# Two key tiles of an attention step: tile by tile, or all scores with all maxima and then the weighted sums of both tiles

## The chip, the cores and the metric

One Trainium2 chip, all 8 of its cores. Each core takes one of the eight batches and all the weights, and no core talks to another. The time is in device microseconds (us) and is that of the slowest core. TensorE is called PE here, VectorE DVE, ScalarE ACT, GpSimd POOL and SyncE SP, as in the profile.

## What is computed

Two transformer blocks on `x` (512 tokens x 256, 16 heads of 16) with a context of 1601 tokens. Cut to what matters:

```
xn  = rmsnorm(x);  kv = rmsnorm(ctx)
x   = xn + attention(xn, kv) @ wo.T + bo                 # stage "L0":    512 queries, 1601 keys
h   = layernorm(x)
x   = x + attention(h, h, causal mask) @ ow.T + ob       # stage "self":  512 queries,  512 keys
h   = layernorm(x)
x   = x + attention(h, ctx) @ cow.T + cob                # stage "cross": 512 queries, 1601 keys
h   = layernorm(x)
x   = x + gelu(h @ fc1.T + b1) @ fc2.T + b2
attention: softmax(q k^T * scale) v, per head, with the exact row maximum taken off before exp
```

## The kernel before

**Tiling.** A stage handles the 512 queries in two halves of 256 and the 16 heads in two groups of 8. A half and a group make a unit (12 in all), and a unit has two passes of 4 heads: passes 0 to 7 are L0, 8 to 15 self, 16 to 23 cross. The 1601 keys are 13 tiles of 128 (the last has 65 rows), and a pass walks over them in steps of `ST = 2` tiles. A pass of L0 or cross thus has 7 steps, 0 to 6, and its step 6 has one tile.

**What a step does.** For each tile, `pair_scores` (L1585) multiplies keys by queries: 4 matmuls of 256 columns that fill 2 of the 4 score banks of PSUM. ACT takes the exponential of each bank (L1393, 4 in a full step) into one of two buffers `probs`. `weighted_sums` (L1667) multiplies the exponentials of the step before by the values, 4 heads a tile, each as two records, and adds them up in the one bank `o_ps`.

**Maxima.** The row maximum that comes off the scores of a pass has to be known before the pass starts. So while PE does one pass, it also makes the plain scores of a pass ahead (`make_maxima`, L1635: one matmul of about 400 columns an item, 32 items a pass), and DVE reduces each to a column of `part_max` (L1178). An item's matmul goes to one of `MB = 3` banks, in turn, and has to wait until DVE has reduced what was there three items earlier. `timeline()` deals the items out: 5 to each step (6 in a few), 2 to the step with one tile. A step's items are cut in four by

```
def cut(slot, i, n=4):
    some = slot.maxima
    return some[-(-len(some) * i // n):-(-len(some) * (i + 1) // n)]
```

which makes 2, 1, 1 and 1 of five. DVE walks over the four cuts in the same order, with small operations between the items: once a pass it folds the maxima of a finished pass (three small operations), and then a job `max` on PE (L1788) transposes them.

**Jobs.** Behind the last matmul of a step come the step's jobs, if any, on PE, and the engines that read them: `sums` (L1772, four transposes of a unit's summed output, in step 1 of the next unit), `oT`, `out` (L1749), `hT`, `q`, `k`, key and value projections, parts of the first MLP matmul (L1757). Before `sums`, ACT copies `o_ps` out (L1427, `move_sums`, after the four exponentials of a unit's first step), and PE may not start the next unit's weighted sums before that copy is done. The list `mids` of a slot holds jobs for the middle of a step. It is filled in the self stage alone.

**Order.** Each engine runs its instructions in the order written. Engines wait for one another by semaphores: a score bank for its exponential, a weighted sum for the exponentials of its tile, a maximum's matmul for its bank. The two score banks of a tile become free with the exponentials of the same tile of the step before.

**How many steps.** In L0 and cross together there are 112 steps. 80 of them have five or six maxima: 12 of these have the job `max`, 6 are a unit's second step with `sums` (before them the unit's sum has to be copied out), 15 have another job, and 47 have none. 12 steps have one tile and two maxima, and 20 have no maxima; 9 of the last have a long job.

Of the kernel before, what the change touches and what calls it, by code (L numbers as in the profile page):

```python
# [392 lines left out]
def build(nc, a, out):  # L393
    ctx = ExitStack()
    with ctx:
# [112 lines left out]
        def keys(st):  # L508
            return {L0: keys_l0, SELF: keys_self, CROSS: keys_cross}[st]

        def values(st):
            return values_self if st is SELF else values_ctx
# [33 lines left out]
        for slot in slots:  # L546
            if slot.step:
                one, i = slot.step
# [7 lines left out]
            if slot.prev:  # L556
                one, i = slot.prev
# [6 lines left out]
            for job in slot.jobs():  # L564
# [4 lines left out]
                if job.split:  # L569
                    job.ring = "t" if job.kind != "key" else "x" if job.st is CROSS else "c"  # L570
                    i = ring_use[job.ring] % ring_size[job.ring]
# [32 lines left out]
        def the(kind, st, half=None):  # L604
            return jobs[kind, st, half][0]
# [81 lines left out]
        def cut(slot, i, n=4):  # L687
            some = slot.maxima
            if slot.max_late:
                return some if i == n - 1 else []  # L690
            return some[-(-len(some) * i // n):-(-len(some) * (i + 1) // n)]

        def bank(use):
            return psum[:, use.bank]
# [5 lines left out]
        with nc.Block() as block:  # L700
# [867 lines left out]
            def _(pe):  # L1568
# [45 lines left out]
                def make_maxima(some, times=1):  # L1614

                    for item in some:
                        unit, st = item.of.unit, item.of.st
                        if item is item.of.maxima[0]:
                            pe.wait_ge(*q_at[unit.n])
                        j, qt = item.of.head(item.j), item.qt  # L1620
                        c0, cw = st.chunks[item.chunk]
                        if st is SELF and item is item.of.maxima[0]:
                            pe.wait_ge(*self_key_at[unit.g, item.of.part])
                        for k0, k1 in key_pieces[st, unit.g] if st is not SELF else ():

                            if k0 <= c0 < k1 and (st, unit.g, k0) not in loaded:
                                loaded.add((st, unit.g, k0))
                                pe.wait_ge(*key_at[st, unit.g, k0])
                        use = item.use
                        if use.before:  # L1630
                            pe.wait_ge(*use.before)
                        if st is not SELF:
                            b, e = divmod(j, NPAR)
                            for _ in range(times):
                                mm = nc.tensor.matmul(bank(use)[:, 0:cw], queries_h[e * PW:e * PW + KP, unit.slot, b, qt * P:(qt + 1) * P],  # L1635
                                                      keys(st)[e * PW:e * PW + KP, unit.g * GH // NPAR + b, c0:c0 + cw], start=True, stop=True,
                                                      tile_position=(e * PW, 0))
                            mm.then_inc(use.full[0], 1)
                            continue
                        nc.tensor.matmul(bank(use)[:, 0:cw], queries[0:PR, unit.slot, j, qt * P:(qt + 1) * P],  # L1640
                                         keys(st)[0:PR, unit.g * GH + j, c0:c0 + cw], start=True, stop=True).then_inc(use.full[0], 1)

                def weighted_sums(one, i, which=range(ST)):
                    unit, st, of, part = one.unit, one.st, slot_of[one.n, i], one.part
                    tiles = one.tiles(i)

                    for c, use in enumerate(of.uses):
                        if c // TB in which:
                            pe.wait_ge(*(of.pooled[c][1] if c in of.pooled else use.read))
                    if i == 0 and part == 0 and 0 in which:  # L1650
                        if unit.n:

                            pe.wait_ge(*o_at[unit.n - 1])
                        if st is CROSS and unit.half == 0 and unit.g == 0:
                            pe.wait_ge(*jobs["value", CROSS, None][-1].biased_at)
                        if st is SELF and unit.half == 0 and unit.g == 0:

                            pe.wait_ge(*the("v", L0, 1).biased_at)
                    for k in which:
                        if k >= len(tiles):  # L1660
                            continue
                        t = tiles[k]
                        r = st.rows[t]
                        for j in range(PH):

                            p = k * PH + (j if st is SELF else j % NPAR * PB + j // NPAR)
                            last = nc.tensor.matmul(o_ps[32 * j:32 * j + VH, part * HQ:(part + 1) * HQ], values(st)[0:r, unit.g, t, one.head(j), :],  # L1667
                                                    probs[0:r, of.n % NP, p * HQ:(p + 1) * HQ], start=t == 0 and part == 0,
                                                    stop=t == st.KT - 1, tile_position=(0, 32 * j), skip_group_check=True)
                    if len(tiles) - 1 in which:  # L1670
                        last.then_inc(pv_done.sem, 1)
# [119 lines left out]
                for slot in slots:  # L1791
                    if slot.step:

                        one, i = slot.step
                        if one is PASSES[0] and i == 0:
                            pe.wait_ge(consts_set, 5)
                            pe.wait_ge(l0_ones, 16 * NPAR)
                        if one is first_self and i == 0:
                            pe.wait_ge(self_ones, 16)
                        if one.st is CROSS and one.half == 0 and one.part == 0 and i == 0:  # L1800
                            pe.wait_ge(cross_ones[one.unit.g], 16 * NPAR)
                    if slot.step and slot.step[0].st is not SELF:
                        for k in range(ST):
                            if k < len(slot.step[0].tiles(slot.step[1])):
                                pair_scores(slot, k)
                            make_maxima(cut(slot, 2 * k))
                            if slot.prev:
                                weighted_sums(*slot.prev, which=(k,))
                            if k == 0:
                                for job in slot.mids:  # L1810
                                    work(job)
                            make_maxima(cut(slot, 2 * k + 1))
                    elif slot.step:
                        for c in range(len(slot.uses)):
                            scores(slot, c)
                            if c == 0:
                                make_maxima(cut(slot, 0))
                            if c == 2:
                                make_maxima(cut(slot, 1))
                                for job in slot.mids:  # L1820
                                    work(job)
                        make_maxima(cut(slot, 2))
                        if slot.prev:
                            weighted_sums(*slot.prev)
                        make_maxima(cut(slot, 3))
                    else:
                        if slot.prev:
                            weighted_sums(*slot.prev)
                        make_maxima(slot.maxima, slot.times)
                    for job in slot.late():  # L1830
                        work(job)
# [40 lines left out]
```

## Time and profile before

| | us |
|---|---|
| three timed runs, median (lowest to highest) | 576.88 (575.52 to 621.49) |
| the profiled execution, its own time | 567.24 |
| its span on the slowest core (core 5 of 8) | 565.4 |
| spans of the eight cores | 553.1 to 565.4 |
| mean granted clock of TensorE, by core | 0.936 to 0.957 |
| busy on core 5: PE, DVE, ACT | 497.5, 392.2, 369.2 |

The profiled execution is one of its own, 9.6 us below the median of the runs, and 1.8 us of its time lie outside of the span. The granted clock is the share of TensorE's full clock of 2.4 GHz over the span; at any moment it is either 2.4 or 1.2 GHz. Matmuls of one engine overlap in the records, so PE's busy time is no measure of how close it is to its peak. The first scores start at 70.1 us, the scores of the self stage start between 265.6 and 342.1, and the last scores of cross start at 532.0.

### The profile page before, as it was taken

Reading aid. Unit: us, or ns where it says so; the run is one execution under the profiler, and the core shown is the slowest. Engines: PE = TensorE matmul, PEld = TensorE weight load, DVE = VectorE, ACT = ScalarE, POOL = GpSimd, SP = SyncE. Lnnn points to the kernel's source line nnn. Section 1 sums busy time; section 2 is a strip of 40 time slices with the busy share of each in tenths; the row PEclk is TensorE's granted clock in tenths of the full one; section 3 lists DMA queues with packets and bytes.
Section 4 is the critical chain, followed back from the end, with each engine's and each line's share of the span. In section 5 each row is a group of like instructions: output and inputs, shape, how many; then the busy total and the mean of one; then the engine's idle time right before and its main releaser. Section 6 shows DMA issues by size and latency. Waiting matters only on the chain. (4 is left out here: it accounts for less than half of the span.)

```text
span 565.4 us, 11422 instructions; the slowest of 8 cores (553.1 to 565.4 us)
## 1 busy us (share of the span) xinstructions
PE 497.5 (88%) x4133; PEld 231.3 (41%) x4133; DVE 392.2 (69%) x959; ACT 369.2 (65%) x651; POOL 108.6 (19%) x126
## 2 busy tenths in 40 slices
PE   3688999999999978997889788898989999988898
PEld 2553333343333433572344343333333333334376
DVE  3546788989999822338999838798658979981120
ACT  2641188978889777440878473287567979977822
POOL 5200030100780000051555442201000000010010
PEclk9998699999999999996999799899578979999999
DMA  7056743108100013244132010091010000000000
GB/s 209 14 143 118 100 140 86 31 1 223 46 3 1 1 30 90 68 112 103 44 63 46 2 49 0 9 197 37 1 46 4 2 1 1 2 2 1 1 20 19
DMA packets 30162, 29.23 MB, mean 52 GB/s; under 512 B 5252, under 2 KB 26741, under 8 KB 30101
## 3 DMA queue, kind: packets, MB, share of 16 engines
q1 hardware_dynamic: 28861, 27.73, 20.9%
q10 hardware_dynamic: 1248, 0.79, 0.6%
q8 instruction: 34, 0.56, 0.4%
q14 instruction: 19, 0.16, 0.1%
HBM read 21.71 MB, written 6.42 MB: 50 GB/s over the span
## 5 line engine op out<-in xcount | busy, mean ns | idle before, releaser
L1178 DVE TENSOR_REDUCE part_max<-psum 128x1 f32<-128x401 f32 (+1 forms) x512 | 257.8, 564 | 37.3 <-PE psum L1635 36.6
L1393 ACT ACTIVATE probs<-psum,score_scale 128x512 f32<-128x512 f32 (+1 forms) x416 | 252.9, 691 | 47.0 <-PE psum L1585 45.2
L1667 PE MATMUL psum<-probs,values_ctx 128*17 128x256 f32 (+1 forms) x1664 | 136.8, 402 | 5.5 <-ACT o_sum L1427 3.1
L1635 PE MATMUL psum<-keys_cross,queries 48*128 48x401 f16 (+1 forms) x265 | 77.2, 364 | 6.9 <-DVE part_max L1178 4.2
L1635 PE MATMUL psum<-keys_l,queries 48*128 48x401 f16 (+1 forms) x256 | 74.5, 350 | 6.0 <-DVE part_max L1178 2.4
L1585 PE MATMUL psum<-queries,keys_cross 50*128 50x256 f16 (+1 forms) x416 | 55.1, 291 | 2.4 <-ACT probs L1393 1.2
L1585 PE MATMUL psum<-queries,keys_l 50*128 50x256 f16 (+1 forms) x416 | 50.2, 273 | 3.6 <-ACT probs L1393 2.3
L1002 POOL TENSOR_TENSOR t_rstd<-t_spread,neg_half 128x2 f32<-128x2 f32 x6 | 4.2, 708 | 240.5 <-DVE t_spread L1289 240.5
L1667 PEld LDWEIGHTS psum<-probs,values_ctx 128*17 128x17 f32 (+1 forms) x1664 | 28.4, 96 | 53.7 <-issue 46.1
L1635 PEld LDWEIGHTS psum<-keys_cross,queries 48*128 48x128 f16 x265 | 22.6, 97 | 66.4 <-DVE part_max L1178 38.2
L976 POOL TENSOR_TENSOR probs<-probs,masks 128x512 f32<-128x512 f32 x32 | 40.7, 1273 | 44.4 <-ACT probs L1399 44.4
L1176 DVE CUSTOM_DVE_ANT_0 junk<-psum,masks 128x512 bf16<-128x512 f32 x64 | 41.5, 680 | 7.9 <-PE psum L1640 7.9
L1635 PEld LDWEIGHTS psum<-keys_l,queries 48*128 48x128 f16 x256 | 21.6, 93 | 61.4 <-DVE part_max L1178 45.1
L1490 ACT ACTIVATE values_ctx<-psum 128x256 f32<-128x256 f32 (+1 forms) x26 | 10.0, 384 | 44.9 <-PE psum L1725 44.9
L1399 ACT ACTIVATE probs<-psum 128x512 f32<-128x512 f32 x32 | 19.1, 598 | 23.1 <-PE psum L1604 22.3
L1640 PE MATMUL psum<-keys_self,queries 96*128 96x512 bf16 x64 | 26.4, 426 | 2.1 <-DVE part_max L1176 2.0
L1585 PEld LDWEIGHTS psum<-queries,keys_cross 50*128 50x128 f16 (+1 forms) x416 | 19.1, 98 | 16.8 <-issue 11.8
L1585 PEld LDWEIGHTS psum<-queries,keys_l 50*128 50x128 f16 (+1 forms) x416 | 18.1, 96 | 18.3 <-issue 12.5
L1604 PE MATMUL psum<-queries,keys_self 99*128 99x256 bf16 x128 | 24.9, 280 | 0.0
L1390 ACT ACTIVATE probs<-psum 128x512 f32<-128x512 f32 x32 | 19.2, 599 | 2.4 <-PE psum L1610 2.2
L1372 ACT ACTIVATE probs<-probs 128x512 f32<-128x512 f32 x32 | 20.2, 632 | 0.4 <-POOL probs L976 0.4
L1667 PE MATMUL psum<-probs,values_self 128*17 128x256 f32 x256 | 17.8, 397 | 0.7 <-ACT probs L1372 0.5
(153 smaller groups left out, 540.3 us busy)
## 6 DMA issues: line engine op xcount, KB each, us to landing
keys_cross<-k_parts_cross SPq DMA_DIRECT2D x12, 200.1 KB, 4.8
masks<-in_L_xattn_fc_w SPq DMA_DIRECT2D x2, 1024.0 KB, 13.5
keys_cross<-in_ctx_T SPq DMA_DIRECT2D x2, 800.5 KB, 7.4
probs<-in_ctx SPq DMA_DIRECT2D x3, 512.0 KB, 9.4
queries<-q_parts_self SPq DMA_DIRECT2D x24, 64.0 KB, 2.3
k_parts_L<-mask_parts SPq DMA_DIRECT2D x6, 200.5 KB, 4.3
k_parts_cross<-keys_self SPq DMA_DIRECT2D x6, 200.5 KB, 2.9
keys_l<-k_parts_L SPq DMA_DIRECT2D x6, 200.1 KB, 7.1
```

The costliest lines, as they stand in the source:

```text
L976: nc.gpsimd.tensor_tensor(dst, dst, m.unsqueeze(1).broadcast_to([P, HB, HQ]), ALU.add).then_inc(pool_masked.sem, 1)
L1176: op = nc.vector.tensor_tensor_reduce(junk[:, use.bank - SB, 0:cw], bank(use)[:, 0:cw], m, 1.0, LOWEST, ALU.add, ALU.max, dst)
L1178: op = nc.vector.tensor_reduce(dst, bank(use)[:, 0:cw], AX.X, ALU.max)
L1372: nc.scalar.activation(e, e, ACT.Exp).then_inc(late_exp.sem, 1)
L1390: nc.scalar.activation(weights_of(c), bank(use)[0:rows_of(c)], ACT.Exp).then_inc(use.read[0], 1)
L1393: nc.scalar.activation(weights_of(c), bank(use)[0:r], ACT.Exp, scale=score_scale[0:r, SC[one.st]:SC[one.st] + 1]).then_inc(use.read[0], 1)
L1399: nc.scalar.activation(weights_of(c), bank(use)[0:rows_of(c)], ACT.Copy).then_inc(use.read[0], 1)
L1585: mm = nc.tensor.matmul(bank(use)[0:r, b * HQ:(b + 1) * HQ], keys(st)[e * PW:e * PW + KM, unit.g * GH // NPAR + j, t * P:t * P + r], queri ...
L1604: mm = nc.tensor.matmul(bank(use)[0:r, k * HQ:(k + 1) * HQ], keys(st)[0:PR + NPART, unit.g * GH + j, t * P:t * P + r], queries[0:PR + NPAR ...
L1635: mm = nc.tensor.matmul(bank(use)[:, 0:cw], queries_h[e * PW:e * PW + KP, unit.slot, b, qt * P:(qt + 1) * P], keys(st)[e * PW:e * PW + KP, ...
L1640: nc.tensor.matmul(bank(use)[:, 0:cw], queries[0:PR, unit.slot, j, qt * P:(qt + 1) * P], keys(st)[0:PR, unit.g * GH + j, c0:c0 + cw], star ...
L1667: last = nc.tensor.matmul(o_ps[32 * j:32 * j + VH, part * HQ:(part + 1) * HQ], values(st)[0:r, unit.g, t, one.head(j), :], probs[0:r, of.n ...
```

## The change

In the steps of L0 and cross, PE's instructions are put in another order. Before, a step goes: scores of tile 0, two maxima, weighted sums of tile 0 of the step before, one maximum; then scores of tile 1, one maximum, weighted sums of tile 1, one maximum. After, it goes: scores of tile 0, three maxima, scores of tile 1, two maxima, and then the weighted sums of both tiles. No instruction is added or taken away, no buffer changes, and no other engine's program changes. In the self stage, and in the slots without a step, the order stays.

```diff
                         for k in range(ST):
                             if k < len(slot.step[0].tiles(slot.step[1])):
                                 pair_scores(slot, k)
-                            make_maxima(cut(slot, 2 * k))
-                            if slot.prev:
-                                weighted_sums(*slot.prev, which=(k,))
-                            if k == 0:
-                                for job in slot.mids:
-                                    work(job)
-                            make_maxima(cut(slot, 2 * k + 1))
+                            for i in (2 * k, 2 * k + 1):
+                                make_maxima(cut(slot, i))
+                        for job in slot.mids:
+                            work(job)
+                        if slot.prev:
+                            weighted_sums(*slot.prev)
```

## Rows read from the trace of the kernel before

In the rows in order of time the columns are the start in us, the length in us, engine, line, operation, output<-inputs, shapes, count, and in brackets the engine's idle time before it with what ended it. PEld is the load of a matmul's stationary operand. In the rows by stretch they are the stretch and its length, then the busy time and the count of PE, PEld, DVE, ACT and POOL, the granted clock, the share of the DMA engines and GB/s.

**Rows 1.** The page: busy time by engine (section 1), costliest groups of instructions (section 5)
```profile
PE 497.5 (88%) x4133; PEld 231.3 (41%) x4133; DVE 392.2 (69%) x959; ACT 369.2 (65%) x651; POOL 108.6 (19%) x126
...
L1178 DVE TENSOR_REDUCE part_max<-psum 128x1 f32<-128x401 f32 (+1 forms) x512 | 257.8, 564 | 37.3 <-PE psum L1635 36.6
L1393 ACT ACTIVATE probs<-psum,score_scale 128x512 f32<-128x512 f32 (+1 forms) x416 | 252.9, 691 | 47.0 <-PE psum L1585 45.2
```

**Rows 2.** Busy time by stretch: first and second stage of pair scores
```profile
64.10:226.60 162.50, 152.31 (x1560) 61.32 (x1560) 127.72 (x291) 133.12 (x229) 33.51 (x38) 0.98 0.23 60
...
366.00:533.00 167.00, 156.30 (x1538) 58.94 (x1538) 122.51 (x277) 131.57 (x220) 4.59 (x5) 0.90 0.12 26
```

**Rows 3.** Instructions in order of time: first scores of eight successive steps, one pass
```profile
440.24 0.40 PE L1585 MATMUL psum<-queries,keys_cross 50*128 50x256 f16 x4
...
442.89 0.45 PE L1585 MATMUL psum<-queries,keys_cross 50*128 50x256 f16 x3
...
445.31 0.45 PE L1585 MATMUL psum<-queries,keys_cross 50*128 50x256 f16 x3
...
447.71 0.45 PE L1585 MATMUL psum<-queries,keys_cross 50*128 50x256 f16 x3
...
450.73 0.39 PE L1585 MATMUL psum<-queries,keys_cross 50*128 50x256 f16 x4
...
453.05 0.45 PE L1585 MATMUL psum<-queries,keys_cross 50*65 50x256 f16 x3
...
454.94 0.39 PE L1585 MATMUL psum<-queries,keys_cross 50*128 50x256 f16 x4
...
456.84 0.40 PE L1585 MATMUL psum<-queries,keys_cross 50*128 50x256 f16 x4
```

**Rows 4.** Instructions in order of time: inside two steps, maxima and weighted sums
```profile
443.41 0.09 PEld L1635 LDWEIGHTS psum<-keys_cross,queries 48*128 48x128 f16 x1 [0.25 <-DVE part_max L1178]
...
443.69 0.13 PEld L1667 LDWEIGHTS psum<-probs,values_ctx 128*17 128x17 f32 x8 [0.18 <-issue]
...
444.24 0.09 PEld L1635 LDWEIGHTS psum<-keys_cross,queries 48*128 48x128 f16 x1 [0.42 <-DVE part_max L1178]
...
455.17 0.33 PE L1635 MATMUL psum<-keys_cross,queries 48*128 48x398 f16 x2
...
455.43 2.43 ACT L1393 ACTIVATE probs<-psum,score_scale 128x512 f32<-128x512 f32 x4 [0.57 <-PE psum L1585]
...
455.54 3.46 DVE L1178 TENSOR_REDUCE part_max<-psum 128x1 f32<-128x398 f32 x7 [0.47 <-PE psum L1635]
...
456.00 0.34 PE L1635 MATMUL psum<-keys_cross,queries 48*128 48x398 f16 x1
...
456.64 0.09 PEld L1635 LDWEIGHTS psum<-keys_cross,queries 48*128 48x128 f16 x1 [0.37 <-DVE part_max L1178]
```

**Rows 5.** Instructions in order of time: weighted sums of two tiles, masked stage
```profile
290.61 1.06 PE L1667 MATMUL psum<-probs,values_self 128*17 128x256 f32 x16
...
291.60 0.10 PEld L1640 LDWEIGHTS psum<-keys_self,queries 96*128 96x128 bf16 x1 [0.42 <-issue]
```

**Rows 6.** Instructions in order of time: second step of a new unit
```profile
149.24 0.40 PE L1585 MATMUL psum<-queries,keys_l 50*128 50x256 f16 x4
...
150.89 0.62 PE L1667 MATMUL psum<-probs,values_ctx 128*17 128x256 f32 x8 [0.54 <-ACT o_sum L1427]
...
152.77 0.66 PE L1772 MATMUL psum<-ident,o_sum 128*128 128x128 f32 x4
...
153.36 0.39 PE L1585 MATMUL psum<-queries,keys_l 50*128 50x256 f16 x4
```

**Rows 7.** In order of time: the sums after a copy; then two stretches' busy time
```profile
458.49 0.62 PE L1667 MATMUL psum<-probs,values_ctx 128*17 128x256 f32 x8 [0.54 <-ACT o_sum L1427]
...
524.00:532.00 8.00, 7.31 (x80) 3.05 (x80) 0.88 (x2) 6.88 (x13) 0.00 (x0) 1.00 0.01 2
...
460.00:468.00 8.00, 8.00 (x68) 2.75 (x62) 5.49 (x13) 4.78 (x9) 0.00 (x0) 0.62 0.01 2
```

## The prediction

> **What bounds the kernel now.** I read the page first. PE is busy 497.5 us of 565.4, but DVE's reductions (512 of 564 ns) and ACT's exponentials (416) fill the same time [rows 1]. So the second view is the busy time by stretch: in the two stages that the change touches, 162.5 and 167.0 us long, PE, DVE and ACT are busy 152.3, 127.7, 133.1 and 156.3, 122.5, 131.6 us [rows 2]. Three engines are close together, and averages can't tell which one a step waits for. The third view is one pass in order of time. The first scores of its steps stand at 440.24, 442.89, 445.31, 447.71, 450.73, 453.05, 454.94 and 456.84 [rows 3]. So steps 1 to 6 of the pass take 2.65, 2.42, 2.40, 3.02 (with the job `max`), 2.32 and 1.89 us (one tile), and the first step of the next pass 1.90: 16.60 us for seven.
>
> What sets 2.41? In a step DVE has five reductions. Seven of them ran in 3.46 us without a pause, 0.49 each [rows 4], so five are 2.47 by that row, and slightly less by the steps themselves. ACT has four exponentials in 2.43 [rows 4]. PE, where it waits for nobody, goes from scores by two maxima and weighted sums to the next matmul in 456.00 - 454.94 = 1.06 us [rows 4]; a step of two such halves would be about 2.1. So **DVE and ACT set the step, and PE has about 0.3 us to spare**. PE spends them waiting for a bank of maxima, at 443.41 and 456.64 [rows 4].
>
> **The change in steps with five maxima.** Nothing is added; what counts is when the fourth and fifth maximum may start. There are three banks, so the fourth waits for the first reduction and the fifth for the second. Before, weighted sums lie between the maxima (0.55 us each, 444.24 - 443.69 [rows 4]), DVE reduces meanwhile, and when PE comes to the next maximum its bank is nearly free. After, all five stand together in front of the weighted sums. I build the new step from its first scores at time 0:
>
> - The first maximum starts at 0.23 (455.17 - 454.94), DVE 0.37 later (455.54) [rows 3, 4]: 0.60.
> - A maximum may start 0.61 after the start of the reduction it waits for: the second reduction began at 455.54 + 0.49 = 456.03, and the fifth maximum's load got through at 456.64 [rows 4]. So the fourth starts at 1.21, and the fifth a reduction later, at 1.70. The scores of tile 1 fit in front of the fourth.
> - Weighted sums start 0.28 after the last maximum (443.69 - 443.41 [rows 4]): 1.98.
> - The weighted sums of two tiles in one go stand in the self stage: from 290.61 to the next load at 291.60 [rows 5], 0.99, against 2 x 0.55. So the next step's first scores start at **2.97**.
>
> The last three reductions end at about 3.1, and their successors arrive at 2.97 + 0.60 = 3.57. So DVE idles about half a us in each step, once at its end, and can't work ahead: five items in a burst need five banks. That is the new loop: PE fills three banks, waits for DVE twice, and then DVE waits while PE does its weighted sums. Behind the waiting maximum stand PE's other maximum, both weighted sums and the next scores, and so ACT, whose four exponentials (2.43) now fit with half a us to spare.
>
> Other waits that move: the scores of tile 1 wait for the last exponential of the step before, now without weighted sums in front of them. The exponentials start 0.49 after the first scores (455.43 - 454.94 [rows 3, 4]) and end at 2.92. The scores of tile 1 can come no earlier than 2.97 + 0.6, so this wait costs nothing. In steps without maxima, with ACT the bound, the same wait does come to bear. Scores of tile 1, the two weighted sums and the next scores then need about 0.3 + 0.99 + 0.49 = 1.8 us plus the signal's way, before ACT has done with two more pairs (2.43). Covered, at nothing; if the cover went, some tenths in each of 11 steps.
>
> **The sum**, step kind by step kind.
>
> - Steps 1, 2, 3 and 5 of an ordinary pass: 4 x 2.97 = 11.88, before 2.65 + 2.42 + 2.40 + 2.32 = 9.79.
> - Step 4, with `max`: it costs 3.02 - 2.41 = 0.61 more than its neighbours now. DVE's three small operations would fall partly into its new idle time. Between nothing and 0.61 I take 0.2, nearer to nothing since the idle half us takes most of them: 3.17, before 3.02.
> - Step 6, one tile and two maxima: no bank to wait for. 0.23 + 0.28 + 0.99 = 1.50 with one maximum, at most 1.89 as now; with a second maximum behind the first, 1.67.
> - Step 0 has the weighted sums of one tile only: 2.97 - (0.99 - 0.55) = 2.53, before 1.90.
>
> An ordinary pass takes 19.25 after and 16.60 before: **+2.65**. Of the fourteen passes with maxima 8 are such: 21.2.
>
> - In 4 more, step 1 is the second of a unit, and there PE waits for ACT's copy in front of the weighted sums: from 149.24 to 153.36, 4.12 us with the transposes of `sums` (152.77 to 153.36, 0.59) [rows 6]. In the new order the sums come at 1.98, past the copy: four exponentials and the copy end near 2.92 + 0.6 after step 0's first scores, that is 1.0 after step 1's. The step is then 2.97 + 0.59 = 3.56. In place of +0.32 it gives -0.56: each pass +1.77, and 7.1 together.
> - Passes 6 and 22 have maxima in steps 0 to 3: 0.63 - 0.56 + 0.55 + 0.57 = 1.2, both 2.4.
> - 15 steps have another job. It lengthens both kernels by itself, but before it also let DVE catch up, so that PE's own 2.1 and not 2.41 came next: +0.3 each, 4.6. Behind the three `out` jobs DVE has its layer norm between the reductions; between 0 and 1 us each, say 0.5: 1.5.
> - 9 steps without maxima and with a long job are PE's alone: weighted sums in one go save 2 x 0.55 - 0.99 = 0.1, and one change of kind less another 0.1. -1.8.
>
> The sum is 21.2 + 7.1 + 2.4 + 4.6 + 1.5 - 1.8 = **+35.0 us**. The profiled execution would go from 567.2 to 602.2. The runs lie higher, median 576.9: I add there and predict **612 us**. If each wait for a bank is 0.1 shorter than I take it, 160 of them take 16 us off. So my forecast's own range is 596 to 628.
>
> **Rivals.**
>
> *The clock falls more often.* PE does nothing for some 0.6 us in each loaded step. In 524 to 532, busy 7.31 of 8.00, PE had the full clock; in 460 to 468, busy all the time, a mean of 0.62, having waited 0.54 for the copy just before, at 458.49 [rows 7]; the same wait at 150.89 [rows 6] was followed by a first scores record of unchanged length. Rows for both outcomes, then. At 1.2 GHz the weighted sums, scores and maxima double; a step that waits in between grows from 2.97 to some 4.2 (0.99, 0.23, 0.28 doubled: 1.5 more, less what the waits hide). If a further 60 us of the two stages ran so, 20 steps would add 25 us: about 637. Chance 0.14. The Trainium skill, "TensorE: Matmul & The Clock Gate", section "A second HAM failure mode: psum-queue depth-cycling", tells of a kernel that cycled through PSUM banks, idled briefly between groups of matmuls, and so swung between the two clocks. That is the pattern which this change would make here; by that rule this rival, not my sum, would be the likeliest.
>
> *The waits are largely absorbed.* Should maxima and scores in the same half of the array overlap, or the loop slip so that banks are free when asked for, a clean step costs 0.2 more and not 0.55: about 590. Against it: the wait at 456.64 exists already with only two maxima behind one weighted sum. 0.08.
>
> *No change within 2%* (565.3 to 588.4; about what a measurement of this kernel can tell from none): the low clock of cross (0.90 against 0.98 in L0 [rows 2]) hides PE's order, and gains at unit ends pay the rest. 0.04.
>
> *Faster.* The one mechanism is fewer changes of kind on PE with no bank ever late. Then loaded steps stay at 2.41, the six unit ends go from 4.12 to 3.0 (-6.7), the one-tile steps give 12 x -0.22 = -2.6 and the long-job steps -1.8: -11, about 565. It decides from the point at which three banks are enough for the items between two weighted sums, four at most with the overlap; there are five. 0.03.
>
> **How the numbers follow.** The forecast has 0.71, the clock 0.14, absorbed 0.08, none 0.04, faster 0.03. The range 592 to 642 takes in the forecast's own, most of the clock's and half of the absorbed case. Faster by over 2% 0.02; within 2% 0.06, with a part of the absorbed case; slower by over 2% 0.92.
>
> **What would show it.** Clean steps of 2.9 to 3.0 us. PE's loads of maxima waiting for DVE twice in each, 0.3 us apiece. DVE with a gap of about 0.5 a step behind the fifth reduction, released by PE. ACT idle as much, its waits for scores up from 45 us to over 80. The wait of weighted sums for the copy gone at unit ends. Self stage and MLP unchanged. I'd be wrong if clean steps stay under 2.7, if a step's bound is an exponential, or if most of the added time lies in stretches of low clock.

## The result, and the profile after

The kernel after takes 627.58 us (median of 4 runs, 626.77 to 640.61), the kernel before 576.2 beside it. In some executions of either kernel the cores of one die show a lower clock and the time is some per cent longer; ratios are taken without those. The ratio is **1.104, with an interval of 1.098 to 1.110**: slower, some 59 us on 568. I had predicted 612 in a range of 592 to 642. The time lies in the range, and the step is the one forecast; but about half of the added time has a cause that I had kept out of the sum.

The page after, busy time by engine and the costliest groups (columns as in [rows 1]):

```profile
PE 537.6 (86%) x4133; PEld 256.6 (41%) x4133; DVE 395.3 (63%) x959; ACT 368.2 (59%) x651; POOL 108.6 (17%) x126
...
L1393 ACT ACTIVATE probs<-psum,score_scale 128x512 f32<-128x512 f32 (+1 forms) x416 | 252.3, 691 | 102.2 <-PE psum L1585 101.3
L1178 DVE TENSOR_REDUCE part_max<-psum 128x1 f32<-128x401 f32 (+1 forms) x512 | 258.9, 567 | 69.5 <-PE psum L1635 68.6
```

ACT waited 45.2 us for scores before and 101.3 now; DVE waited 36.6 us for maxima and 68.6 now [rows 1]. PE is busy longer with the same 4133 matmuls, which points to its clock. The busy time by stretch shows where (columns as in [rows 2]; the stages are L0, self and cross):

```profile
70.00:271.00 201.00, 182.13 (x1557) 76.04 (x1559) 126.69 (x284) 133.21 (x227) 33.51 (x38) 0.80 0.19 49
309.00:385.00 76.00, 64.57 (x500) 32.31 (x497) 63.08 (x179) 53.88 (x103) 41.38 (x33) 0.95 0.17 38
408.00:592.00 184.00, 162.08 (x1529) 67.18 (x1529) 123.53 (x278) 130.98 (x221) 4.61 (x5) 0.88 0.11 23
```

The same stretches of before, from the first scores to the same ends, are 161 us long at a clock of 0.99, 78 at 0.94 and 169 at 0.90 (close to those of [rows 2]). The first of them:

```profile
70.00:231.00 161.00, 149.63 (x1571) 59.48 (x1571) 123.75 (x283) 135.09 (x230) 33.51 (x38) 0.99 0.22 60
```

Self, which the change leaves alone, stays; L0 goes from 161 to 201 us and cross from 169 to 184. So the stages with the new order carry the loss, and L0 has lost its clock as well. (In cross the clock was low before already.) By these shares, 80 us of L0 now ran at 1.2 GHz against 3, and 44 us of cross against 34.

**A step at full clock.** After, in order of time, in the pass of cross that follows the one of [rows 3], from its fourth step on:

```profile
518.23 0.39 PE L1585 MATMUL psum<-queries,keys_cross 50*128 50x256 f16 x4
...
518.71 2.42 ACT L1393 ACTIVATE probs<-psum,score_scale 128x512 f32<-128x512 f32 x4 [0.64 <-PE psum L1585]
...
518.83 2.49 DVE L1178 TENSOR_REDUCE part_max<-psum 128x1 f32<-128x401 f32 x5 [0.48 <-PE psum L1635]
519.46 0.09 PEld L1635 LDWEIGHTS psum<-keys_cross,queries 48*128 48x128 f16 x1 [0.56 <-DVE part_max L1178]
...
519.93 0.09 PEld L1635 LDWEIGHTS psum<-keys_cross,queries 48*128 48x128 f16 x1 [0.39 <-DVE part_max L1178]
...
520.21 1.06 PE L1667 MATMUL psum<-probs,values_ctx 128*17 128x256 f32 x16
...
521.20 0.39 PE L1585 MATMUL psum<-queries,keys_cross 50*128 50x256 f16 x4
...
524.28 0.39 PE L1585 MATMUL psum<-queries,keys_cross 50*128 50x256 f16 x4
...
527.25 0.41 PE L1585 MATMUL psum<-queries,keys_cross 50*65 50x256 f16 x4
...
528.75 0.39 PE L1585 MATMUL psum<-queries,keys_cross 50*128 50x256 f16 x4
...
531.29 0.39 PE L1585 MATMUL psum<-queries,keys_cross 50*128 50x256 f16 x4
```

From the scores at 518.23 DVE starts 0.60 later; the load of the fourth maximum gets through 1.23 after the scores and that of the fifth 1.70 after, having waited 0.56 and 0.39; the weighted sums start at 1.98 and take 0.99; the next scores stand at 2.97. DVE had idled 0.48 before its five reductions, behind the maxima, and ACT 0.64 behind the scores. The steps of this pass are 2.97, 3.08 (with `max`), 2.97, 1.50 (one tile) and 2.54.

**A step at half clock.** First the busy time of a stretch of L0, after:

```profile
204.00:212.00 8.00, 8.00 (x54) 2.74 (x54) 5.18 (x11) 4.84 (x8) 0.00 (x0) 0.50 0.00 0
```

Then two successive first scores in it, in order of time:

```profile
203.85 0.61 PE L1585 MATMUL psum<-queries,keys_l 50*128 50x256 f16 x4
...
208.22 0.61 PE L1585 MATMUL psum<-queries,keys_l 50*128 50x256 f16 x4
```

PE is busy throughout, and the step takes 4.37 us against 2.97.

**A unit's second step** of after, its first scores, its weighted sums and the first scores behind it (core 0, the same step of L0 as in [rows 6]):

```profile
174.32 0.39 PE L1585 MATMUL psum<-queries,keys_l 50*128 50x256 f16 x4
...
176.31 1.06 PE L1667 MATMUL psum<-probs,values_ctx 128*17 128x256 f32 x16
...
177.88 0.39 PE L1585 MATMUL psum<-queries,keys_l 50*128 50x256 f16 x4
```

3.56 us, with no wait for the copy in front of the sums; before 4.12. In passes 6 and 22 the same step had been short already, 3.45, and is 3.56 too.

**Steps without maxima**, after, in the last pass of cross, in order of time; the brackets hold PE's idle time ahead and what ended it:

```profile
575.10 0.40 PE L1585 MATMUL psum<-queries,keys_cross 50*128 50x256 f16 x4 [0.73 <-DVE keys_self L1267]
...
577.03 0.40 PE L1585 MATMUL psum<-queries,keys_cross 50*128 50x256 f16 x4 [0.65 <-ACT probs L1393]
```

Here the scores of tile 1 wait 0.73 for DVE to have emptied the bank of the job (again at 581.39), and 0.65 and, at 585.76, 0.69 for an exponential, with no sums in front of them. Before, the sums of tile 0 stood there, and the same waits were 0.18 for DVE and 0.21 to 0.37 for an exponential.

### The profile page after: what moved, and what is told of

It is laid out like the page before. It is cut to its first block and busy times, and to the rows that moved or that the text cites. A ratio compares the mean times of both kernels' runs of the same rounds, so it can differ in the third digit from the quotient of the medians.

```text
span 624.7 us, 11422 instructions; the slowest of 8 cores (602.5 to 624.7 us)
## 1 busy us (share of the span) xinstructions
PE 537.6 (86%) x4133; PEld 256.6 (41%) x4133; DVE 395.3 (63%) x959; ACT 368.2 (59%) x651; POOL 108.6 (17%) x126
## 5 line engine op out<-in xcount | busy, mean ns | idle before, releaser
L1393 ACT ACTIVATE probs<-psum,score_scale 128x512 f32<-128x512 f32 (+1 forms) x416 | 252.3, 691 | 102.2 <-PE psum L1585 101.3
L1178 DVE TENSOR_REDUCE part_max<-psum 128x1 f32<-128x401 f32 (+1 forms) x512 | 258.9, 567 | 69.5 <-PE psum L1635 68.6
L1667 PE MATMUL psum<-probs,values_ctx 128*17 128x256 f32 (+1 forms) x1664 | 134.5, 445 | 1.5 <-ACT probs L1393 1.5
L1635 PE MATMUL psum<-keys_l,queries 48*128 48x401 f16 (+1 forms) x256 | 75.9, 410 | 13.1 <-DVE part_max L1178 7.4
L1635 PE MATMUL psum<-keys_cross,queries 48*128 48x401 f16 (+1 forms) x265 | 69.0, 366 | 16.7 <-DVE part_max L1178 11.1
L1667 PEld LDWEIGHTS psum<-probs,values_ctx 128*17 128x17 f32 (+1 forms) x1664 | 41.1, 105 | 55.4 <-issue 39.1
L1585 PE MATMUL psum<-queries,keys_l 50*128 50x256 f16 (+1 forms) x416 | 54.3, 315 | 7.1 <-ACT probs L1393 3.3
L1585 PE MATMUL psum<-queries,keys_cross 50*128 50x256 f16 (+1 forms) x416 | 48.9, 295 | 7.0 <-DVE keys_self L1267 2.2
L1635 PEld LDWEIGHTS psum<-keys_l,queries 48*128 48x128 f16 x256 | 20.9, 105 | 53.3 <-DVE part_max L1178 47.8
L1635 PEld LDWEIGHTS psum<-keys_cross,queries 48*128 48x128 f16 x265 | 20.2, 98 | 53.1 <-DVE part_max L1178 46.8
L1585 PEld LDWEIGHTS psum<-queries,keys_l 50*128 50x128 f16 (+1 forms) x416 | 19.6, 105 | 43.5 <-issue 36.9
L1585 PEld LDWEIGHTS psum<-queries,keys_cross 50*128 50x128 f16 (+1 forms) x416 | 17.8, 100 | 39.5 <-issue 35.2
L1399 ACT ACTIVATE probs<-psum 128x512 f32<-128x512 f32 x32 | 19.1, 598 | 23.8 <-PE psum L1604 23.0
L1390 ACT ACTIVATE probs<-psum 128x512 f32<-128x512 f32 x32 | 19.1, 597 | 2.4 <-PE psum L1610 2.3
L1667 PE MATMUL psum<-probs,values_self 128*17 128x256 f32 x256 | 17.8, 397 | 0.7 <-ACT probs L1372 0.5
```

The costliest lines, as they stand in the source:

```text
L1178: op = nc.vector.tensor_reduce(dst, bank(use)[:, 0:cw], AX.X, ALU.max)
L1390: nc.scalar.activation(weights_of(c), bank(use)[0:rows_of(c)], ACT.Exp).then_inc(use.read[0], 1)
L1393: nc.scalar.activation(weights_of(c), bank(use)[0:r], ACT.Exp, scale=score_scale[0:r, SC[one.st]:SC[one.st] + 1]).then_inc(use.read[0], 1)
L1399: nc.scalar.activation(weights_of(c), bank(use)[0:rows_of(c)], ACT.Copy).then_inc(use.read[0], 1)
L1585: mm = nc.tensor.matmul(bank(use)[0:r, b * HQ:(b + 1) * HQ], keys(st)[e * PW:e * PW + KM, unit.g * GH // NPAR + j, t * P:t * P + r], queri ...
```

## Where the 59 us are: order and clock

The cores of one execution run the same order at clocks that differ. After, core 3 had 602.5 us and core 7, which sets the time, 624.7:

```profile
core 3: 602.5 us, clock 0.918
...
core 7: 624.7 us, clock 0.871
```

Two ways lead to the split. First, the granted clock says how long PE ran at 1.2 GHz. That level counts as a half in the mean, so 0.871 over 624.7 us are 2 x 0.129 x 624.7 = 161 us at the low level, and 0.936 over 565.4, before, 72 us. Each us at the low level costs (4.37 - 2.97) / 4.37 = 0.32 us in the new order, so 89 us more of it cost **some 28 us**, of the 59 that the slowest core lost. Cores 3 and 7 above differ by 22.2 us and by 62 us at the low level, 0.36 for each, which would make 32 of it. Second, the experiment fill (below) has the new order with the same steps of 2.98 us but came out with the clock of before on some cores. Core 2 had 0.945 in both kernels, here in fill:

```profile
core 2: 591.6 us, clock 0.945
```

And in the kernel before:

```profile
core 2: 561.7 us, clock 0.945
```

591.6 - 561.7 = **29.9 us for the order at an equal clock**. The other die gives nearly the same: core 6 of fill has 591.7 us at 0.942, and cores 4 and 5 of before, 557.1 at 0.951 and 565.4 at 0.936, put that kernel at about 562 for the same clock (an estimate). The lengths of passes at full clock, from the scores of the one-tile step to the next such scores, agree: ordinary ones 16.6 before and 19.0 after (8 x 2.4 = 19.2), those with a unit's end +1.4 to +1.9 (18.3 to 19.7, and 17.9 to 19.8 in fill; four of them about 6.5), passes 6 and 22 +1.1 each (2.2), passes 7 and 23 +1.6 each (23.2 to 24.7, 19.7 to 21.3; 3.2). Together some 31.

## The experiments

All are built from the loop of after unless the text says before. "Step" is an inner step of an ordinary pass (the third or fourth), with five maxima, at full clock; the clock is the mean over the cores. Ratios have before at 565 to 572 us and a clock of 0.936 to 0.947 as their base.

| kernel | maxima between two sums | step | ordinary pass | clock | time |
|---|---|---|---|---|---|
| before | 3 | 2.41 | 16.6 | 0.945 | 568 |
| after | 5 | 2.97 | 19.0 | 0.89 | 627 |
| fill | 5 | 2.98 | 19.1 | 0.936 | 603 |
| early | 5 | 2.75 | 17.8 | 0.93 | 588 |
| apart | 3 | 2.54 | 17.5 | 0.93 | 593, 599 |
| half_after | 5 | 2.55 | 16.5 | 0.95 | 556 to 559 |
| spread | 4 | 2.67 | 18.2 | 0.92 | 602, 609 |
| selective | 3, at unit ends 5 | 2.41 | 16.6 | 0.94 | 574 to 580 |
| before_fill | 3 | - | 17.1 | 0.93 | 590 |
| two_banks_after | 5 | 3.50 | - | 0.755 | 747 |
| two_banks_before | 3 | - | 19.1 | 0.87 | 639 |

**Is it the run of five maxima with three banks, or the scores ahead?** *apart* makes the scores of both tiles first and three maxima, but two maxima stand between the sums of tile 0 and of tile 1:

```diff
-                            for i in (2 * k, 2 * k + 1):
-                                make_maxima(cut(slot, i))
+                            if k == 0:
+                                for i in (0, 1):
+                                    make_maxima(cut(slot, i))
...
-                            weighted_sums(*slot.prev)
+                            weighted_sums(*slot.prev, which=(0,))
+                        for i in (2, 3):
+                            make_maxima(cut(slot, i))
+                        if slot.prev:
+                            weighted_sums(*slot.prev, which=(1,))
```

> Order of PE in a step: scores of tile 0, three maxima, scores of tile 1, weighted sums of tile 0, two maxima, weighted sums of tile 1. Scores of both tiles still come first; only the weighted sums are apart again. Theory A (five maxima in one run in front of both weighted sums, with three banks): the fourth maximum now stands about 1.5 us into the step and its bank is free at 1.2, so a step with five maxima is back at 2.4 to 2.5 us, and the time is within 2% of the kernel before, 565 to 585. Theory B (the scores of tile 1 in front of the weighted sums are what delays ACT and the next step): the step stays near 2.9 and the time above 605.

Steps 1 and 2 of an ordinary pass of apart, on core 3, in order of time: the last two maxima of step 0, then first scores and maxima:

```profile
439.21 0.61 PE L1635 MATMUL psum<-keys_cross,queries 48*128 48x398 f16 x2
...
439.67 0.40 PE L1585 MATMUL psum<-queries,keys_cross 50*128 50x256 f16 x4
...
439.96 1.30 PE L1635 MATMUL psum<-keys_cross,queries 48*128 48x401 f16 x3
...
442.81 0.39 PE L1585 MATMUL psum<-queries,keys_cross 50*128 50x256 f16 x4
...
444.51 0.35 PE L1635 MATMUL psum<-keys_cross,queries 48*128 48x401 f16 x2
...
445.35 0.39 PE L1585 MATMUL psum<-queries,keys_cross 50*128 50x256 f16 x4
```

The maxima at 444.51 follow the sums of tile 0 at once, and the step is 2.54, at the edge of what was expected. Step 1 is longer, 3.14, against 2.65 before: step 0 has no sums of tile 1, so its last two maxima and the three of step 1 stand in one run of five after all. Before has five in that place too, dealt out among scores, so the count alone doesn't explain the difference. This step is half of the 0.9 us that an ordinary pass loses.

The times, 592.7 and 599.2 us, are above the expected upper end, with some 25 to 31 of the 59 us left. They overstate what is left. In the profiled execution 592.7 is the time of core 1, and cores 0 and 1 stood at a granted clock of 0.81 over long stretches (core 1 from 140 to 180 us, for one), which no core of before or after shows. The four cores of the other die took 568.2 to 577.8 us, median 575.5, against a median of 561.4 before and 616.6 after: 14 of 55 us are left there. So the five maxima in front of the sums are between half and three quarters of the loss, with the part of the clock that goes with them.

*early* moves only one maximum, ahead of the first scores, in steps with more than three (`make_maxima(some[:1])` in front of the loop). It shortens the way from DVE's last reduction to its next:

> The changed order with one of the five maxima put in front of the first scores: the five still stand in one run between the weighted sums, but both tiles' scores now lie inside the run. Theory A: the loop is 0.37 + 0.61 + 0.49 + 0.28 + 0.99 = 2.74 us in place of 2.97 (the 0.23 of the first scores is now hidden in the wait), so some 60 steps lose 0.23 each, 14 us, and the time is 605 to 616 with the clock as in the changed kernel. If the length of the run alone counted, or scores ahead were the cost (theory B), no change: 620 to 630.

A step of early, from its first maximum to the next step's:

```profile
472.20 0.34 PE L1635 MATMUL psum<-keys_cross,queries 48*128 48x401 f16 x1
...
472.58 2.49 DVE L1178 TENSOR_REDUCE part_max<-psum 128x1 f32<-128x401 f32 x5 [0.25 <-PE psum L1635]
...
474.95 0.34 PE L1635 MATMUL psum<-keys_cross,queries 48*128 48x401 f16 x1
```

The step is 2.75 as expected, with the reductions 0.38 behind the step's first instruction instead of 0.60. The time fell further than expected, ratio 1.036 (1.028 to 1.044), since the clock came back from 0.89 to 0.93. About 80 steps shorter by 0.22 are 18 us; the time fell by 38.

*spread* hands the maxima out in another way: scores of tile 0, two maxima, scores of tile 1, one, sums of tile 0, one, sums of tile 1, one. Its edit is against before:

```diff
-                            make_maxima(cut(slot, 2 * k))
+                            make_maxima(cut(slot, k))
+                        for k in range(ST):
                             if slot.prev:
                                 weighted_sums(*slot.prev, which=(k,))
-                            if k == 0:
-                                for job in slot.mids:
-                                    work(job)
-                            make_maxima(cut(slot, 2 * k + 1))
+                            make_maxima(cut(slot, 2 + k))
```

> Scores of both tiles first, but maxima and weighted sums in turn: scores, two maxima, scores, one maximum, sums of tile 0, one maximum, sums of tile 1, one maximum. It tells what is left of the cost in the run with the sums apart (3% slower than before, step 2.54): if that is the run of three and two maxima, this kernel's clean step is 2.42 to 2.45 and its time 566 to 577, as before; if it is the scores of tile 1 going ahead and waiting for ACT (theory B in small), the step stays at 2.5 or more and the time at 585 or more.

A step of spread, in order of time:

```profile
475.36 0.34 PE L1635 MATMUL psum<-keys_cross,queries 48*128 48x401 f16 x1
...
476.37 0.09 PEld L1635 LDWEIGHTS psum<-keys_cross,queries 48*128 48x128 f16 x1 [0.34 <-DVE part_max L1178]
...
478.03 0.34 PE L1635 MATMUL psum<-keys_cross,queries 48*128 48x398 f16 x1
```

Ratio 1.066 (1.055 to 1.077): far above the 566 to 577 that the run of maxima gave as I had counted it. The rows show what I had miscounted. The last maximum of one step (475.36) and three of the next (at 475.60, then 475.76 and 476.37) have no sums between them. That is a run of four on three banks, and the fourth's load waits 0.34. The step is 2.67 (475.37 to 478.04, scores to scores). Counted in this way, the maxima between two sums are at most 3 before, 3 in apart, 4 in spread and 5 in after, and the steps are 2.41, 2.54, 2.67 and 2.97. So for these inner steps the theory of the run stands with the right count, and "scores ahead" alone is worth 0.13. The count was made after the result, and other steps lose more than it says: in spread step 1 takes 3.05 and step 5 2.91, against 2.65 and 2.32 before, which is why the pass is 18.2; in steps with a job the scores of tile 1 waited up to 0.90 (at 508.14, for ACT's copy of the transposed output). Of the 34 to 41 us lost about half is order and the rest clock, by the core with before's clock:

```profile
core 6: 581.2 us, clock 0.947
```

581.2 - 561.7, with core 2 of before at 0.945, is 19.5 us.

**Does the clock hang on PE's waits?** *fill* does the maxima of the second and third cut (the third and fourth maximum of five) twice over into the same bank, inside the waits (`make_maxima(cut(slot, i), 2 if i in (1, 2) and len(slot.maxima) > 3 else 1)`).

> The changed order, with the matmuls of the third and fourth maximum of a step done twice into the same bank, in the time in which PE would wait for DVE. Same steps by the order (2.97 us at full clock). Theory C (a good half of what the prediction missed is the lower clock, and the clock falls since PE does nothing for 0.6 us of each step): the mean clock of the cores rises from 0.87 to 0.92 to above 0.93 and the time falls to 595 to 610. Rival D (the clock falls for another reason, such as how much the cores do together): clock 0.90 or lower, time 625 to 640, since more is computed.

The first scores of two successive steps of fill:

```profile
484.40 0.39 PE L1585 MATMUL psum<-queries,keys_cross 50*128 50x256 f16 x4
...
487.38 0.39 PE L1585 MATMUL psum<-queries,keys_cross 50*128 50x256 f16 x4
```

The step is unchanged, and with *more* work for PE the kernel is faster: 602.7 against 626.8 us, at a clock of 0.936 against 0.89 (the five other runs of fill, 610 to 614 us, are faster than after too). That is what the clock theory alone predicted, and the theory that the order costs all 59 us fell. The busy time of 16 us at full clock in cross, of after:

```profile
516.00:532.00 16.00, 13.97 (x161) 5.72 (x161) 14.09 (x32) 13.23 (x23) 0.00 (x0) 1.00 0.01 2
```

Of fill:

```profile
476.00:492.00 16.00, 15.38 (x157) 6.30 (x154) 14.31 (x33) 13.13 (x23) 0.00 (x0) 1.00 0.01 1
```

PE 13.97 against 15.38; before it was 15.77 in 438 to 454.

*before_fill* is the control: before, with one maximum doubled in each loaded step.

> The kernel before with one maximum of each loaded step computed twice, in PE's 0.3 us of spare time. It tests the clock alone on the old order. Theory C: the mean clock rises from 0.94 to 0.96 or more and the time falls by 3 to 8 us, to 560 to 566. Rival D: clock unchanged, time unchanged or up to 10 us longer, since PE's spare time is gone.

590.2 us at a clock of 0.929, ratio 1.044 (1.034 to 1.053; three of the four other runs took 585 to 595 us, one 642), ordinary pass 17.1. So the doubled work isn't good in itself: before, PE had next to nothing to spare, and the clock didn't rise with its work. A rule "the busier PE, the higher the clock" is thereby not shown; that filling the waits of after brings the clock back, is.

**How much are the reductions?** *half_after* and *half_before* leave half of the keys out of each maximum (`bank(use)[:, 0:cw // 2]`), so that DVE needs 0.29 in place of 0.50 for one.

> The changed order; each reduction of DVE reads only the first half of its columns (this leaves half of the keys out of the row maxima). A reduction should take about 0.35 in place of 0.56 us. Theory A: the fourth maximum may start 0.2 earlier and the fifth 0.4 earlier, step 2.97 to about 2.5 to 2.6, time 575 to 595. Theory B: DVE isn't in the loop, the step stays at 2.9 and the time at 615 or more.

> The kernel before with the same shorter reductions (half of the keys left out of the maxima), as the control: ACT's four exponentials (2.43 us) remain, so by theory A the step falls hardly, 2.41 to about 2.38, and the time by less than 2%, 560 to 576. If it falls by over 3%, DVE alone had set the step before.

A step of half_after, in order of time:

```profile
471.85 0.39 PE L1585 MATMUL psum<-queries,keys_cross 50*128 50x256 f16 x4
...
472.45 1.45 DVE L1178 TENSOR_REDUCE part_max<-psum 128x1 f32<-128x200 f32 x5 [1.10 <-PE psum L1635]
472.87 0.09 PEld L1635 LDWEIGHTS psum<-keys_cross,queries 48*128 48x128 f16 x1 [0.35 <-DVE part_max L1178]
...
473.42 1.06 PE L1667 MATMUL psum<-probs,values_ctx 128*17 128x256 f32 x16
...
474.40 0.39 PE L1585 MATMUL psum<-queries,keys_cross 50*128 50x256 f16 x4
```

The same terms give this step: 0.60 to the first reduction, 0.42 to the load of the fourth maximum, 0.27 to the fifth's, 0.28 to the sums, 0.98 to the next scores, 2.55. The clock is back at 0.95, and the ratio to before is 0.982 (0.976 to 0.987); half_before came to 561.1 at 0.943. At full clock the new order still costs 0.8 a pass (16.5 against 15.7) in place of 2.4, and in the whole time nothing that can be measured. The lengths of the reductions are what a run of five on three banks puts on PE's path, and with them most of the loss goes, the clock's part too. That was more than I had expected, since my expectation left the clock where it was.

**Fewer banks.** `MB = 2`, in both orders:

> The changed kernel with two banks for the maxima in place of three. Theory A, as a formula: with five maxima in one run and n banks, the step is 0.60 + 0.61 + 0.49 x (4 - n) + 0.28 + 0.99, so 2.97 with three and 3.46 with two; an ordinary pass goes from 19.0 to about 21.5 us at full clock, and the time to 650 to 680 with the clock lower still. If the run of five were not the cause, a bank less would cost the changed kernel no more than it costs the kernel before.

> Control: the kernel before with two banks for the maxima. Here a maximum needs the bank of the one before the last; scores and weighted sums stand between most of them, so by theory A an ordinary pass goes from 16.6 to 17 to 18.5 us and the time to 575 to 605, less than half of what the changed kernel loses.

A step of two_banks_after, in order of time:

```profile
611.13 0.39 PE L1585 MATMUL psum<-queries,keys_cross 50*128 50x256 f16 x4
...
612.37 0.34 PE L1635 MATMUL psum<-keys_cross,queries 48*128 48x398 f16 x1 [0.67 <-DVE part_max L1178]
...
614.63 0.39 PE L1585 MATMUL psum<-queries,keys_cross 50*128 50x256 f16 x4
```

The step is 3.50 (3.46 expected): the third, fourth and fifth maximum wait, and each bank less adds one reduction. Both times are far above what was expected, 747 us (1.315, 1.310 to 1.321) and 639 us, with the clock down to 0.755 and 0.87. In the old order a bank less costs 2.5 us a pass where 0.4 to 1.9 were expected, so that order too lives on three. In time a bank less cost the new order 120 us and the old one 71: the new one is hit harder, but not by as much more as the theory had said.

**The jobs' bank.** In *job_bank_after* and *job_bank_before* the jobs of L0 and cross take their bank from the maxima's ring, so that tile-1 scores needn't wait for it:

```diff
-job.use = (free_ring if job in slot.fills else small_ring).use(job.reader)
+job.use = (free_ring if job in slot.fills or slot.step and slot.step[0].st is not SELF else small_ring).use(job.reader)
```

> The changed kernel with the jobs of the first and third stage in a bank of the maxima in place of one of the four score banks. In the trace of the changed kernel the scores of tile 1 behind a job wait 0.7 us for DVE to have read the job's bank, with both weighted sums behind them, where before the sums of tile 0 filled that time. Theory E (this wait is what the steps without maxima lost, against the forecast): the last pass, without maxima, goes from 21.3 back to 19.7 to 20.3 us, and each stage's passes with jobs lose 1 to 2 us; ordinary passes stay at 19.0 and the time falls by 5 to 12 us, to 615 to 622. If the last pass stays at 21.3, it is the wait for ACT's exponentials alone that costs there.

> Control: the kernel before with the jobs' bank moved in the same way. The wait behind a job is 0.2 us there, so by theory E nothing that can be measured, ratio 0.99 to 1.01; in the passes with maxima a job now takes a turn in the ring of three and may delay the next maxima, which would show as up to 5 us more.

Steps without maxima of job_bank_after, in order of time:

```profile
550.93 0.61 PE L1585 MATMUL psum<-queries,keys_cross 50*128 50x256 f16 x8
...
552.82 0.39 PE L1585 MATMUL psum<-queries,keys_cross 50*128 50x256 f16 x4 [0.73 <-ACT probs L1393]
```

The wait for DVE is gone (eight scores in a row at 550.93), and the exponentials take its place, 0.73 and, in the next scores, 0.76. The last pass went from 21.3 to 20.9, the time not at all (626.3; the control 568.9). So most of the loss in steps without maxima is the wait for the exponentials and not for the bank.

**Only the gains?** *selective* uses the new order in steps of at most two maxima and in a unit's second step, and the old one elsewhere (`if len(slot.maxima) <= 2 or second:`).

> The new order only where no bank of maxima has to be waited for: in the 32 steps of the first and third stage with two maxima or none, and in the 6 second steps of a unit. The other 74 keep the old order. By theory A with the step lengths read from the two traces: 12 steps with one tile 1.50 in place of 1.89 (-4.7 us), 6 unit ends 3.56 in place of 4.12 (-3.4), the steps with a long job -1 to -2: 9 us below the kernel before, ratio 0.98 to 0.99. Rival: the gains of single steps are taken back by DVE or ACT in the next step, ratio 0.995 to 1.005.

1.015 (1.008 to 1.023), and not below 1. The ordinary pass is still 16.6, and the expected gains of single steps never came: the one-tile step takes 1.88 (1.89 before, 1.50 in after) and a unit's second step 4.06 (4.12 before, 3.56 in after). In both DVE reduces one maximum right after another while PE stands before its banks, so the order of PE's work changes nothing; DVE's 32 reductions set the pass. The last pass, without maxima, took 21.4 at full clock in place of 19.7, as in after. No version with the whole maxima beats the kernel before.

## Why the prediction was right, and where not

- **What bounds a step: right.** The rows show DVE's reductions at 2.49 and ACT at 2.42 for a step of 2.41 before, and a step that is built of waits after.
- **The clean step of 2.97: right in its terms**, 0.60, 0.63, 0.47, 0.28, 0.99 against 0.60, 0.61, 0.49, 0.28, 0.99. Two waits a step were forecast at 0.3 each; the matmul rows show 0.28 and overlap, the loads' 0.56 and 0.39. Half_after and two_banks_after give the same formula at another reduction and another number of banks.
- **`max` step and one-tile step: slightly high.** 3.08 against 3.17 and 1.50 against 1.67. The small operations ran mostly in DVE's idle time, and the second maximum cost PE nothing: the weighted sums of the one-tile step start 0.51 after its scores (527.25 to 527.76). Step 0 was 2.54 against 2.53. The ordinary pass +2.4 against +2.65.
- **A unit's second step: right in four of six**, 3.56, its pass +1.4 to +1.9 against +1.77. Passes 6 and 22 were +1.1 each against 1.2, but by other terms: their second step went from 3.45 to 3.56 and gave no 0.56 back, and the pass came out near the sum by luck.
- **Job steps: too high.** I had 4.6 + 1.5 for them beside the passes; at equal clock the whole order costs 30 and not 35, and the lengths of the passes, their job steps included, account for it.
- **Steps without maxima: wrong.** I had put the wait of tile-1 scores at nothing and a gain of 1.8 for nine long-job steps. The two passes without maxima lost 3.2. I had asked what must follow the scores after their wait, and not what had filled it: before, the sums of tile 0 stood in front of these scores while an exponential or DVE freed their bank.
- **The clock: the term that the sum lacked.** It stood only as a rival of 0.14, sized at 20 steps (60 us of them at full clock) and 25 us. Measured are 89 us more at that level, 20 steps of 4.37, and some 28 us: the rival's size was right, and its exclusion from the sum was the error. It didn't come instead of the order's cost, but on top of it: the rival's mechanism was true along with the forecast's. 567.2 + 30 + 28 is 625, the profiled execution 626.8. The absorbed rival, the unchanged time and the faster one have no sign in the rows: steps 2 and 3 of an ordinary pass read at full clock are longer by 0.56, steps 0 and 5 by 0.64 and 0.65. That my 612 came within 16 us is in part luck: the sum was 5 too high, and the median of before, to which I added, was 9.6 above the profiled execution; both stood in for part of the missing 28. I had written that I'd be wrong if most of the added time lay in stretches of low clock; it is about half.

About the clock the rows say this. Busy time by stretch of after, ahead of the first fall in L0:

```profile
98.00:100.00 2.00, 1.39 (x22) 0.58 (x15) 1.79 (x5) 1.44 (x3) 0.00 (x0) 1.00 0.38 106
100.00:102.00 2.00, 1.78 (x21) 0.57 (x17) 2.00 (x5) 2.00 (x4) 0.00 (x0) 1.00 0.77 187
102.00:104.00 2.00, 1.96 (x15) 0.69 (x15) 1.95 (x5) 1.88 (x5) 0.00 (x0) 0.56 0.48 87
```

PE was busy 1.39 of the two us from 98 and 1.78 of the next; from 102 on the clock stood at 0.56, and the next row has 0.50. The Trainium skill, "TensorE: Matmul & The Clock Gate", section "A second HAM failure mode: psum-queue depth-cycling", has a kernel that cycles through PSUM banks, idles briefly between groups of matmuls and swings between the clocks. By fill, early, half_after and the two kernels with two banks the trace agrees: the longer PE waits in each step, the lower the mean (0.95 at a step of 2.55, 0.93 at 2.75, 0.89 at 2.97, 0.755 at 3.50, and 0.936 at 2.98 with the waits filled). But 516 to 532 ran at full clock with PE busy 13.97 of 16, and before_fill, with more work for PE than before, had 0.929 and not over 0.944. Why one stretch falls and a like one doesn't stays open; the mean over a kernel is what these runs show.

## What to carry to other kernels

Where one engine fills a ring of n banks for another, don't put more than n items between two pieces of other work, counted across the end of a step too; here each one more waited for about a whole reduction (2.97 with five on three banks, 3.50 on two), and so did all that was queued behind it. Before work is moved, ask which waits it fills now: here the sums covered three (a maxima bank, a score bank, a job's bank). And price a new wait on TensorE twice, once by its length and once by the clock at which the rest will run: take what a us at the low level costs from rows of the same step at either level, and set it into the sum, not beside it.

## What had not been expected of the hardware

- More matmuls made a kernel faster: 602.7 us with the doubled maxima against 626.8 without, at clocks of 0.936 and 0.89 and the same step of 2.98.
- A step of 3.50 with two banks brought the mean clock down to 0.755, and the time to 747 us; the longer waits in the steps by themselves explain (3.50 - 2.97) x 80 = 42 of the 120 us over after's 627.
- In apart, cores 0 and 1 stood at a granted clock of 0.81 from 140 to 180 us and in other stretches between 29 and 189 us. It is neither 1 nor 0.5, the only levels in before and after, and what brings it about stays open.
